# Moving the nominal times of a recurrence's steps in a static five-engine schedule

## The edit

Six of the seven steps of a chunk get earlier nominal times; `solve` keeps its own. The second number of each triple says how many chunks ahead the step belongs to (read, readq and gpq serve the next chunk).

```diff
-CHUNK = (("solve", 0, 0.0), ("state", 0, 4.0), ("read", 1, 8.0), ("outs", 0, 9.0), ("readq", 1, 9.8), ("o", 0, 10.6),
-         ("gpq", 1, 11.4))
+CHUNK = (("solve", 0, 0.0), ("state", 0, 2.0), ("read", 1, 4.4), ("outs", 0, 5.4), ("readq", 1, 6.2), ("o", 0, 7.2),
+         ("gpq", 1, 7.8))
```

## The program it belongs to

```python
q = _l2norm(silu(conv4(x @ Wq)));  k = _l2norm(silu(conv4(x @ Wk)));  v = silu(conv4(x @ Wv))
def step(state, inp):
    q_t, k_t, v_t, a_t, b_t = inp
    retained = jnp.einsum('bhvk,bhk->bhv', state, k_t)
    ...
    state = a4 * (state - b4 * rk) + b4 * vk
    o_t = jnp.einsum('bhvk,bhk->bhv', state, q_t)
    return (state, o_t)
...
out = out * rms * o_norm_w * jax.nn.silu(gate)
return out @ Wo
...
x = _layernorm(x + attn(x));  x = _layernorm(x + ffn(x))
```

## The kernel as it stood

| what | value |
| --- | --- |
| median of the timed runs | 682.62 us (682.47 to 682.78) |
| profiled execution: own time, span | 686.97 us, 685.3 us |
| TensorE matmul busy (PE) | 602.2 us, 88% of the span |
| VectorE busy (DVE) | 348.5 us, 51% |
| ScalarE busy (ACT) | 303.0 us, 44% |
| GpSimd busy (POOL) | 150.4 us, 22% |
| share of the chain that ended last: PE, DVE, issue, ACT | 69%, 14%, 6%, 4% |
| mean granted clock of TensorE | 0.943 of full speed |

### One profiled run, no edit

One profiled execution on the slowest core, in us unless ns is written; L12 is line 12 of the kernel. 1 busy time (PEld: TensorE's weight loads), 2 busy tenths in 40 slices (PEclk: granted clock), 3 DMA queues, 4 the chain that ended last, 5 costly groups with the idle time before them and its releaser, 6 DMA issues.

```text
span 685.3 us, 21539 instructions
## 1 busy us (share of the span) xinstructions
PE 602.2 (88%) x9350; PEld 512.5 (75%) x9350; DVE 348.5 (51%) x885; ACT 303.0 (44%) x531; POOL 150.4 (22%) x169
## 2 busy tenths in 40 slices
PE   4679989935999999799999997999889699999997
PEld 4468877834878788688877886887778588788886
DVE  0783514491144468743544687435447955434442
ACT  3333255112235755466557554655534235344343
POOL 1055734310223222013223220132221001001000
PEclk9989999976989999899999998999989979889999
DMA  5810001103000020120000101200001020000000
GB/s 177 223 52 1 3 1 25 40 0 63 3 13 11 8 51 6 32 44 3 17 11 10 48 10 34 39 3 18 10 9 49 9 56 18 10 2 10 10 10 6
DMA packets 49039, 19.58 MB, mean 29 GB/s; under 512 B 38064, under 2 KB 45488, under 8 KB 48944
## 3 DMA queue, kind: packets, MB, share of 16 engines
q1 hardware_dynamic: 48944, 18.20, 11.4%
HBM read 12.94 MB, written 5.24 MB: 27 GB/s over the span
## 4 chain that ended last, share of the span: by engine, by line
PE 69%; DVE 14%; issue 6%; ACT 4%; DMA 3%; SPq 2%; POOL 1%; DVEq 0%; POOLq 0%; ACTq 0%
PE bank L1180 21%; PE bank L1205 8%; PE bank L1370 5%; PE bank L1215 4%; PE recur_ps L1318 4%; DVE prod L972 4%; DVE unit L975 3%; PE bank L1250 3%; PE recur_ps L1306 2%; PE bank L1251 2%; PE bank L1241 2%; PE bank L1277 2%; PE recur_ps L1328 2%; PE recur_ps L1295 2%; PE recur_ps L1287 2%
## 5 line engine op out<-in xcount | busy, mean ns | idle before, releaser
L1180 PE MATMUL bank<-x,w_taps 128*128 128x256 f16 x1728 | 217.4, 281 | 7.0 <-DVE w_taps L887 5.9
L1180 PEld LDWEIGHTS bank<-x,w_taps 128*128 128x128 f16 x1728 | 165.1, 100 | 38.7 <-issue 10.0
L603 POOL TENSOR_TENSOR sq<-kq 128x512 f32<-128x512 f32 x64 | 68.1, 1065 | 309.1 <-ACT kq L702 302.5
L1205 PE MATMUL bank<-x,w_taps 128*128 128x256 f16 x576 | 77.1, 283 | 0.0
L702 ACT ACTIVATE kq<-bank 128x512 f32<-128x512 f32 x64 | 38.2, 597 | 83.3 <-PE bank L1180 83.0
L1205 PEld LDWEIGHTS bank<-x,w_taps 128*128 128x128 f16 x576 | 54.1, 101 | 9.1
L975 DVE TENSOR_TENSOR unit<-unit,prod 128x30 f32<-128x30 f32 (+14 forms) x120 | 44.4, 370 | 4.1
L994 DVE TENSOR_TENSOR keyd<-bank,dend 128x512 f32<-128x512 f32 x32 | 22.0, 690 | 46.9 <-PE bank L1277 46.8
L972 DVE TENSOR_TENSOR prod<-unit 128x30 f32<-128x30 f32 (+14 forms) x120 | 43.8, 365 | 2.3
L1215 PEld LDWEIGHTS bank<-ones,sq 128*64 128x64 f32 x1024 | 33.8, 142 | 11.2 <-POOL sq L603 5.3
L1215 PE MATMUL bank<-ones,sq 128*64 128x1 f32 x1024 | 36.4, 201 | 6.4 <-POOL sq L603 6.4
(11 more groups left out here) (150 smaller groups left out, 959.1 us busy)
## 6 DMA issues: line engine op xcount, KB each, us to landing
kq<-in_L_attn_conv_k SPq DMA_DIRECT2D x8, 256.0 KB, 8.7
kq<-in_L_attn_conv_q SPq DMA_DIRECT2D x8, 256.0 KB, 9.6
scratch<-nmat SPq DMA_DIRECT2D x64, 32.0 KB, 1.8
unit<-scratch SPq DMA_DIRECT2D x4, 512.0 KB, 3.3
scratch<-unit SPq DMA_DIRECT2D x16, 128.0 KB, 2.2
umat<-scratch SPq DMA_DIRECT2D x64, 32.0 KB, 2.1
nmat<-in_L_attn_x SPq DMA_DIRECT2D x4, 256.0 KB, 3.7
xres<-in_L_attn_x SPq DMA_DIRECT2D x16, 64.0 KB, 2.0
```

The lines of the kernel that those rows point to most:

```text
L603: nc.gpsimd.tensor_tensor(sq[:, pos % 2, :].rearrange("p (n t) -> p n t", t=2 * C), src, src, ALU.mult).then_inc(sq_done, 1)
L1180: last = mm(proj_bank[proj_use[b, pos] % 2][:, slot * BT:(slot + 1) * BT], w_taps[:, 2 * pos + slot, w_part, j, :], x16[:, x_part, b * BT ...
L1205: mm(proj_bank[n % 2][:, 0:BT], w_taps[:, 0, 0, k, :], x16[:, 0, k:BT + k], start=(k == 0), stop=(k == 3))
```

## Timing with the edit

The kernel now needs 4.0% more time.

The kernel took 712.38 us (707.78 to 716.06, 11 runs) against 684.38 us (682.47 to 689.62, 10 runs) of the kernel before on the same chips. The ratio is 1.0397 with a 95% interval of 1.0364 to 1.0431: about 4% slower.

The account below looks back on a forecast made before the run. The prediction took TensorE's own queue, busy 602.2 of 685.3 us, as the bound. It summed 682.6 + 8 (stalls) - 3 (filled waits) = 687.6 us and predicted 687 us, range 679 to 699.

Parts of the forecast that it names:

- nothing in the chain bounded the kernel: On TensorE's queue: none of its longest waits between 140 and 640 us is for a chunk-chain step; shortening distances removes no wait.
- the copy of the solution would stall the state product: From solve to state, 2 us left instead of 4; a copy ending 2.86 us after the solve began stalls about 0.8 us.
- the half microsecond a chunk: Stalls at state product and read: about 0.5 us a chunk on average, over 32 chunks 16 us.
- the read would wait where VectorE is behind in the inversion: From state to read, 2.4 us left instead of 4; a late add came 7.6 us after the product, so the read waits.
- a part of this would be covered by waits that TensorE has anyway: Of the 16 us of added stalls over 32 chunks, half disappears in waits TensorE already has: plus 8 us.
- the 5 us by which the forecast rose in all: Whole kernel: plus 8 us of stalls, minus 3 us of filled waits, from 682.6 to 687.6 us.
- can fill the wait: Read and outs, ahead of the turn of o_t, fill about 1 us in each of three waits there: minus 3 us.
- The way to the slower side that was named: ScalarE and VectorE lag in most chunks: 51 us if all, a third of it 700 us; chance of slower 0.21.

## Afterwards

### Why the prediction was wrong

The main cause: outs and readq, TensorE's two products beside the chain, left the place between mix (the product of a tile's output with wo) and the two cross products that complete the inverse of the triangular blocks. There they had filled time in which TensorE must wait for VectorE and ScalarE. Moved early by themselves, in the kernel before, they took it from 685.6 to 699.55 us, half of the loss; between two kernels that differ in nothing else they cost 15.7 us (689.76 to 705.51) of the change's 28. With two fills put into the vacated place, and everything else as in the change, the kernel took 701.07 us, 11 us less, and the waits at that place in the last 12 chunks fell from 8.1 to 4.3 us.

How that cost arises is shown for about half of it. With outs and readq alone early the waits at the two cross products and at the turn of xn (the transpose of the normalized tile that follows them) grew by 11.1 us, TensorE's idle time in the chunks by 7 us, and the clock took 32 us instead of 24. With the two fills in the vacated place the last 12 chunks had 4.6 us less idle time than with the change, and the clock took 8 us less there. That the clock follows from the waits is not shown.

- That nothing in the chain bounded the kernel, so that shorter distances gain nothing: right. TensorE had no row of waiting for a step of the chain before. But the waits for o_t (12.6 us) were not the longest of its list between 140 and 640 us: the first row is one wait of 17.0 us for the transpose, ahead of the first solve. And the row after o_t, 6.7 us at the second cross product, is the place that the change uncovered; the prediction gave it no term.
- That the copy of the solution would stall the state product by about 0.8 us where ScalarE is late: wrong, and with it its part of the half microsecond a chunk that the sum put on both stalls. In a chunk with a late copy it ended 2.9 us after the solve began both before and after, but other products stood between up to 3.7 us; over the run TensorE waited 0.7 us for the copy.
- That the read would wait where VectorE is behind in the inversion, and that a part of this would be covered by waits that TensorE has anyway: right. 14.4 us of waits came at the read, and 12.6 us at the turn of o_t went, so that nearly all was covered, not half. With state and read early and the rest at its old times the read waited 12.5 us, and the kernel took 689.76 us, 5.9 us (0.9%) more than before. That is close to the 5 us by which the forecast rose in all, but partly by luck: the stall for the copy that was in the sum did not come.
- The step that failed is the sentence that read and outs "now stand ahead of the turn of o_t" (TensorE's transpose of the output, before which it had waited three times, up to 4.7 us) and "can fill the wait", entered as minus 3 us. That wait was not filled: it came back at the read, which waits for the same VectorE, 14.4 us for 12.6. And the step asked what the moved work would fill at its new place, and not what it had filled at its old one. Moving outs, which it entered as a gain, cost 14 us together with readq and nothing else. With the whole change the waits at the two cross products and at the turn of xn grew by 11.6 us, from 26.4 to 38.0, and a lower clock came with them.
- VectorE's order was left out of the sum as well. Its o and gpq, which take up what outs and readq give, moved ahead of the transpose that the first cross product needs; with those two alone put back the kernel took 705.51 us, 6.9 us less, and the wait at that product fell from 22.6 to 18.3 us. The Trainium skill, "TensorE: Matmul & The Clock Gate", section "Architectural detail: the array is 16× 32×32, not 1× 128×128", calls VectorE's queue a strict FIFO; by that rule a step that waits holds all behind it, and the trace agrees: after the change VectorE stood 108.7 us at the add of the state (36.8 before). That figure itself was no price: with state and read early it was 110.9 us in a kernel that lost 0.9%.
- The clock was no term of the sum. Of the 25.9 us that the stretch of the chunks grew in the traces, idle time is 10.8 and the clock about 8.5 (24 to 32 us, from the granted clock by windows). Some 6 us more stand as longer busy time at full clock; what they are was not resolved.
- The way to the slower side that was named, stalls for the copied solution and for the state in most chunks, is not the one that came: four waits for the state and 0.7 us for the copy. Its 700 us were also too few.

The parts do not simply add. Taken one upon the other, state and read cost 5.9 us, outs and readq 15.7 us more, and o and gpq 6.9 us more. But state alone early took the kernel to 698.74 us, and putting the read early as well brought it back to 689.76. In the trace with state alone early TensorE's idle time in the chunks was only 3 us more than before, and the clock took 35 us instead of 24. Why that order lowers the clock stays open.

### What to carry to other kernels

In a static schedule that is filled, a step off the critical chain is not free to move: it may be what hides another chain's latency. Before moving it, look in the timeline at what its engine does next at the old place, and how long the operand of that takes to come. That wait is a part of the price; here a lower clock came on top of it. When several nominal times move together, move them one group at a time, since here the state product moved early cost 15 us alone and 6 us together with the read.

### What the runs showed of the hardware

The clock fell in a stretch without a wait. With the state product alone moved early, chunk 5 had no idle time of TensorE, and neither had it before; it took 17.82 us at 0.81 of the clock instead of 14.62 us at full clock. The windows of that chunk, before:

```profile
257.23:271.85 14.62, 14.62 (x228) 12.77 (x225) 12.60 (x33) 6.61 (x10) 2.77 (x3) 1.00 0.01 2
```

With state alone early, the chunk and the part of it with the low clock:

```profile
254.47:272.29 17.82, 17.82 (x229) 15.18 (x225) 12.35 (x33) 6.71 (x10) 2.69 (x3) 0.81 0.01 2
...
256.10:262.70 6.60, 6.60 (x47) 5.41 (x45) 3.42 (x9) 1.85 (x3) 1.65 (x2) 0.50 0.01 2
```

In the 6.8 us ahead of the fall TensorE was busy for 6.04 us, with one wait of 0.76 us. The kernel before was busy for 6.47 of the 7.23 us ahead of this chunk and kept the full clock.

The clock also differs between executions of one order. TensorE's queue is the same up to chunk 20 in the change and in the kernel with two fills moved, yet chunk 9 took 21.7 us at 0.94 in the first trace and 26.2 us at 0.76 in the second, with 0.95 us of idle time in both. The Trainium skill, "TensorE: Matmul & The Clock Gate", section "What's actually happening", says that the array's clock is gated down by default and released by activity, with the two levels 1.2 and 2.4 GHz. On the levels the traces agree: 0.50 in the window above and 1.00 in chunk 5 before, and the means of longer stretches lie between the two; what made the clock fall is not shown by any run here. So a single trace's time can carry a few microseconds of clock that its order does not explain, and the costs above rest on the medians of the timed runs; how a cost divides into idle time and clock rests on one trace each.
